# An edge stage in which ScalarE makes every second group of one-hots and one relu in eight is split in two parts

## The chip, the core and the metric

The kernel runs on one core of a Trainium2 chip. The metric is device time in microseconds (us) of one execution, the median over several. The engines are named as in the profile: PE (TensorE matmul), PEld (its weight loads), DVE (VectorE), ACT (ScalarE), POOL (GpSimd) and SP (SyncE). Each runs its own instructions in the order in which they are written, and waits on semaphores that the others count up.

## What is computed

Two graph layers over 3125 nodes of 256 features and 50000 edges, sorted by target node. The change touches the message part of the first one:

```python
msg_input = jnp.concatenate([node_i, node_j, edge_features], axis=-1)
h = jax.nn.relu(msg_input @ mW1 + mb1)          # 50000 x 512
messages = h @ mW2 + mb2
aggregated = jax.ops.segment_sum(messages, i_idx, num_segments=node_features.shape[0])
```

The kernel sums `h` over the edges of each node first and multiplies by `mW2` afterwards. So the edge stage makes `h` for every edge and adds it up per target node.

## The kernel before

The edge stage (`edge_mlp`) goes over 220 pairs of tiles, a tile being 128 edges. Four tiles (two pairs) form a group `q`, whose rows come in one DMA. There are 110 groups and four buffers `oh` for their one-hots. For a pair `p` the steps are:

- **one_hots** (DVE, L1192, once for a group): `oh` = (iota == row's own target position), 128 edges by 4 x 128 nodes, fp32r.
- **turn** (PE, L1063 and L1066): four transposes, of the two one-hots and of the two tiles' edge features, into PSUM.
- **turned, turned_e** (ACT, L1153 and L1155): copies of those to SBUF.
- **edge** (PE, L1076 and L1078): per tile three matmuls of 512 columns, the edge features' weights and two fp32r products of `turned` with the target side `A`.
- **pre** (DVE `add_target`, L1205): the 1024 columns of the pair plus `brow`, the source side's rows, which POOL gathers by indirect DMA (L1037), four pairs ahead.
- **whole** and **upper** (ACT, L1161 and L1165): the relu of the first tile in full fp32, and of the second tile rounded to fp32r.
- **lower** (DVE `lower_part`, L1213): what the rounding left of the second tile's relu.
- **node** (PE, L1087, L1089, L1091): one-hot times relu, summed in one PSUM bank: the first tile as an fp32 matmul (`whole`, which the trace shows as two records), the second as two fp32r matmuls (`upper`, `lower`).
- **sums** (DVE `add_pair`, L1223): the bank is added to the running sums of the node block.

All loops are written by hand, one round `i` for a pair. In round `i` PE does turn(i), edge(i-1), node(i-3); ACT does turned(i), then whole and upper of pair i-2; DVE does in even rounds one_hots of the group that follows, then pre(i-1), lower(i-2), sums(i-4). Two PSUM buffers each stand behind turn, edge and node, so node(p) waits for sums(p-2), and pre(p) for edge(p). Every fourth sums is preceded by a load of registers (`pair_at`).

POOL also copies two columns of each group (L1034) and, once in eight pairs, adds a bias row to a residual (L1045).

Of the kernel before, what the change touches and what calls it, by code (L numbers as in the profile page):

```python
# [5 lines left out]
P = 128  # L6
ALU = mybir.AluOpType
ACT = mybir.ActivationFunctionType
# [11 lines left out]
HID = 512  # L20
# [924 lines left out]
def edge_mlp(nc, io, dr, keep):  # L945


    with ExitStack() as stack:
# [3 lines left out]
        GRP = 4  # L952
        QUADS = NT // LC
        OHQ = 4
        WHOLE, SPLIT = 3, 2
        rows = g.sb("rows", [P, LCS, LC, ROW])
        rows_i = rows[:, :, :, :].rearrange("p s t w -> p (s t w)").bitcast(I32).rearrange(
            "p (s t w) -> p s t w", s=LCS, t=LC)
# [9 lines left out]
        whole = g.sb("hid_whole", [P, WHOLE, HID])  # L968
        upper = g.sb("hid_upper", [P, SPLIT, HID], F32R)
        lower = g.sb("hid_lower", [P, SPLIT, HID], F32R)  # L970
        ub2 = g.sb("ub2", [P, D])
        iota_i = g.sb("iota_cw_i", [P, CW], I32)
        ends_after = g.sb("ends_after", [P, NW])
        pair_m = g.sb("pair_m", [P, KP])
        col_f = brow[:, 0:2, :].rearrange("p s n -> p (s n)")[:, 0:2 * NT].rearrange("p (q t) -> p q t", q=2)
# [6 lines left out]
        cols_copied = g.sem("cols_copied")  # L982
        rows_in = [g.sem(f"rows_in{n}") for n in range(LCS)]
        b_in = [g.sem(f"b_in{n}") for n in range(BR)]
        oh_ready = g.sem("oh_ready2")
        turn_done = g.sem("turn_done")
        turn_copied = g.sem("turn_copied")
# [2 lines left out]
        whole_ready = g.sem("whole_ready")  # L990
        upper_ready = g.sem("upper_ready")
        lower_ready = g.sem("lower_ready")
        node_done = g.sem("node_done")
        sums_ready = g.sem("sums_ready")
        ub_in = g.sem("ub_in")
# [57 lines left out]
        def _(pe):  # L1053
# [2 lines left out]

            def turn(p):
                q, j = divmod(2 * p, LC)
                pe.wait_ge(oh_ready, q + 1)
                if p >= 2:  # L1060
                    pe.wait_ge(turn_copied, p - 1)
                for n in range(2):
                    nc.tensor.transpose(pT[p % 2][:, n * P:(n + 1) * P], oh_upper[:, q % OHQ, j + n, :, 1],  # L1063
                                        keep.ident16[:, :])
                for n in range(2):
                    last = nc.tensor.transpose(pT[p % 2][0:EW, (2 + n) * P:(3 + n) * P],  # L1066
                                               rows16[:, q % LCS, j + n, 4:4 + EW], keep.ident16[:, :])
                last.then_inc(turn_done, 1)
# [13 lines left out]
            def node(p):  # L1082
                q, j = divmod(2 * p, LC)
                if p >= 2:
                    pe.wait_ge(sums_ready, p)
                pe.wait_ge(whole_ready, p + 1)
                mm(pN[p % 2][:, :], oh[:, q % OHQ, j, :].bitcast(F32), whole[:, p % WHOLE, :], start=True, stop=False)  # L1087
                pe.wait_ge(upper_ready, p + 1)
                mm(pN[p % 2][:, :], oh[:, q % OHQ, j + 1, :], upper[:, p % SPLIT, :], start=False, stop=False)  # L1089
                pe.wait_ge(lower_ready, p + 1)  # L1090
                mm(pN[p % 2][:, :], oh[:, q % OHQ, j + 1, :], lower[:, p % SPLIT, :], start=False, stop=True  # L1091
                   ).then_inc(node_done, 1)
# [52 lines left out]

        @block.scalar
        def _(act):
            for i in range(PAIRS + 2):
                if i < PAIRS:
                    act.wait_ge(turn_done, i + 1)  # L1150
                    if i >= 2:
                        act.wait_ge(edge_done, i - 1)
                    nc.scalar.activation(turned[:, i % 2, :], pT[i % 2][:, 0:2 * P], ACT.Copy,  # L1153
                                         accum_out=keep.pair_deg[:, i:i + 1])
                    nc.scalar.copy(turned_e[:, i % 2, :], pT[i % 2][0:EW, 2 * P:4 * P]).then_inc(turn_copied, 1)  # L1155
                p = i - 2
                if p >= 0:
                    act.wait_ge(pre_ready, p + 1)
                    if p >= WHOLE:
                        act.wait_ge(node_done, p - WHOLE + 1)  # L1160
                    nc.scalar.activation(whole[:, p % WHOLE, :], pre[:, p % 2, 0:HID], ACT.Relu  # L1161
                                         ).then_inc(whole_ready, 1)
                    if p >= SPLIT:
                        act.wait_ge(node_done, p - SPLIT + 1)
                    nc.scalar.activation(upper[:, p % SPLIT, :], pre[:, p % 2, HID:2 * HID], ACT.Relu  # L1165
                                         ).then_inc(upper_ready, 1)
            act.wait_ge(edge_done, PAIRS)
            act.wait_ge(lists_done, 1)
            for m in range(KP):
                size = min(P, PAIRS - m * P)  # L1170
                nc.scalar.copy(keep.degT[0:size, m, :], pT32[0][0:size, m * P:(m + 1) * P]).then_inc(lists_copied, 1)
            act.wait_ge(lists_done, 2)
            full, size = KT - 1, NT - (KT - 1) * P
            for q in range(2):
                nc.scalar.copy(keep.turned_full(q),
                               pE[1][:, q * HID:q * HID + full * P].rearrange("p (m k) -> p m k", m=full)
                               ).then_inc(lists_copied, 1)
                nc.scalar.copy(keep.turned(q, full)[0:size, :], pE[1][0:size, q * HID + full * P:q * HID + KT * P]
                               ).then_inc(lists_copied, 1)
            act.wait_ge(lists_copied, KP + 4)  # L1180

        @block.vector
        def _(dve):
# [12 lines left out]
            def add_target(p):  # L1196
                dve.wait_ge(edge_done, p + 1)
                for t in (2 * p, 2 * p + 1):
                    dve.wait_ge(b_in[t % BR], 16 * (t // BR + 1))
                if p >= 2:  # L1200
                    dve.wait_ge(whole_ready, p - 1)
                    dve.wait_ge(upper_ready, p - 1)
                    dve.wait_ge(lower_ready, p - 1)
                at_row = (2 * p) % BR
                v.tensor_tensor(pre[:, p % 2, :], pE[p % 2][:, :],  # L1205
                                brow[:, at_row:at_row + 2, :].rearrange("p t n -> p (t n)"), ALU.add
                                ).then_inc(pre_ready, 1)

            def lower_part(p):
                dve.wait_ge(upper_ready, p + 1)  # L1210
                if p >= SPLIT:
                    dve.wait_ge(node_done, p - SPLIT + 1)
                v.scalar_tensor_tensor(out=lower[:, p % SPLIT, :], in0=pre[:, p % 2, HID:2 * HID], scalar=0.0,  # L1213
                                       in1=upper[:, p % SPLIT, :].bitcast(F32), op0=ALU.max, op1=ALU.subtract
                                       ).then_inc(lower_ready, 1)

            def add_pair(p):
                if p % GRP == 0:
# [29 lines left out]

            one_hots(0)
            for i in range(PAIRS + 5):  # L1250
                if i % 2 == 0 and i // 2 + 1 < QUADS:
                    one_hots(i // 2 + 1)
                if 0 <= i - 1 < PAIRS:
                    add_target(i - 1)
                if 0 <= i - 2 < PAIRS:
                    lower_part(i - 2)
                if 0 <= i - 4 < PAIRS:
                    add_pair(i - 4)
# [907 lines left out]
```

## Time and profile before

| | |
|---|---|
| median of 3 runs | 2204.57 us (2203.4 to 2211.0) |
| the profiled execution's own time | 2206.97 us, of it span 2205.3 us |
| edge stage in the trace | from 676 us to some 1385 us |
| busy share of the span | PE 84%, DVE 71%, POOL 56%, ACT 36% |

The rows are read in this way: a timeline row has the start and the duration of an instruction in us, its engine, line and operation, and in square brackets the idle time ahead of it with the instruction that ended the idle time. As instructions overlap at their ends, the step from one start to the next is often shorter than the duration.

### The profile page before, as it was taken

How to read it: one execution, taken by the hardware profiler on the slowest of the kernel's cores; microseconds unless marked ns; L12 is line 12 of the kernel's file. 1: busy time of each engine (PE TensorE's matmuls, PEld its weight loads, DVE VectorE, ACT ScalarE, POOL GpSimd, SP SyncE). 2: the span in 40 equal slices, each digit the busy share in tenths (PEclk: the TensorE clock that was granted, in tenths of full speed). 3: DMA queues.
4: the chain of work that ended last, by engine and by line, in shares of the span. 5: the costliest groups of instructions: out<-in, count | busy, mean ns of one | idle time of the engine just before them, and what ended most of it. 6: DMA issues, size and time to landing. Idle time of an engine off the chain costs nothing. (4 is left out here: it accounts for less than half of the span.)

```text
span 2205.3 us, 34941 instructions
## 1 busy us (share of the span) xinstructions
PE 1861.3 (84%) x9004; PEld 1263.2 (57%) x9005; DVE 1560.3 (71%) x4664; ACT 798.8 (36%) x1975; POOL 1228.6 (56%) x1468
## 2 busy tenths in 40 slices
PE   3466676646655999999999999899998999999999
PEld 2244444433333555555555555577775788888887
DVE  8655656556565898988889988899997635335443
ACT  0112112112122555555555555566667213112100
POOL 4564665656656777777777776799997600000000
PEclk6576776777777999999999999999998999999999
DMA  5011111111114666666666668622225333333333
GB/s 154 26 47 42 43 44 42 48 43 47 40 45 133 186 183 183 184 187 185 183 182 187 186 180 161 185 83 75 72 74 155 115 115 115 115 115 115 115 115 102
DMA packets 181291, 254.03 MB, mean 115 GB/s; under 512 B 28876, under 2 KB 144265, under 8 KB 181098
## 3 DMA queue, kind: packets, MB, share of 16 engines
q0 software_dynamic: 48048, 126.51, 21.4%
q1 hardware_dynamic: 104408, 102.03, 15.5%
q10 hardware_dynamic: 28642, 23.25, 3.3%
q8 instruction: 81, 1.33, 0.3%
q14 instruction: 112, 0.92, 0.1%
HBM read 202.22 MB, written 49.37 MB: 114 GB/s over the span
## 5 line engine op out<-in xcount | busy, mean ns | idle before, releaser
L1037 POOL DMA_INDIRECT brow<-B_rows,rows x440 | 457.8, 1041 | 185.1 <-issue 96.5
L393 POOL DMA_INDIRECT src_list<-ring,ring_row x392 | 383.7, 979 | 262.5 <-DVE ring L642 151.0
L1994 PE MATMUL pO<-F,y 128*128 128x512 f32 x1728 | 431.9, 404 | 4.2 <-DVE y L1805 2.7
L1994 PEld LDWEIGHTS pO<-F,y 128*128 128x128 f32 x1728 | 327.3, 190 | 79.0 <-DVE y L1805 3.6
L1360 POOL TENSOR_SCALAR src_oh<-iota,src_s 128x128 bf16<-128x128 bf16 x426 | 277.0, 666 | 34.5 <-PE pC L1510 18.2
L852 PE MATMUL pP<-U,upto 128*128 128x182 bf16 x385 | 59.0, 318 | 243.1 <-DVE posf L612 226.4
L1087 PE MATMUL pNode<-hid_whole,oh 128*128 128x512 f32 x440 | 235.7, 618 | 28.4 <-DVE sums L1223 22.4
L612 DVE CUSTOM_DVE_ANT_0 junk<-pP,U 128x182 bf16<-128x182 f32 x392 | 109.3, 340 | 182.9 <-remote 178.8
L1153 ACT ACTIVATE turned<-pC 128x256 fp32r<-128x256 bf16 x220 | 84.4, 384 | 307.3 <-PE pC L1066 284.6
L852 PEld LDWEIGHTS pP<-U,upto 128*128 128x128 bf16 x385 | 41.7, 125 | 257.4 <-DVE posf L612 229.3
L1376 DVE TENSOR_SCALAR dst_oh<-iota_cw,dst_s 128x458 bf16<-128x458 f16 x568 | 183.0, 370 | 0.9 <-PE pC L1510 0.7
L1089 PE MATMUL pNode<-hid_upper,oh 128*128 128x512 f32 x220 | 176.5, 802 | 0.0
L1510 PE MATMUL pC<-dst_oh,src_oh 128*128 128x458 bf16 x568 | 161.6, 364 | 17.5 <-SPq L1465 12.0
L1205 DVE TENSOR_TENSOR pre<-pC,brow 128x1024 f32<-128x1024 f32 x110 | 134.6, 1223 | 55.3 <-PE pC L1078 34.7
L1078 PE MATMUL pC<-A,turned 128*128 x440 | 168.6, 494 | 0.0
L1078 PE MATMUL pSU<-A,turned 128*128 x440 | 168.4, 494 | 0.0
L1223 DVE SCALAR_TENSOR_TENSOR sums<-sums,going_on,pNode 128x512 f32 x220 | 163.0, 741 | 3.7 <-PE pNode L1091 1.2
L1213 DVE SCALAR_TENSOR_TENSOR hid_lower<-pre,hid_upper 128x512 fp32r<-128x512 f32 x220 | 157.9, 718 | 0.5 <-ACT hid_upper L1165 0.5
L1205 DVE TENSOR_TENSOR pre<-pSU,brow 128x1024 f32<-128x1024 f32 x110 | 134.3, 1221 | 26.4 <-PE pSU L1078 15.3
L1801 DVE CAST F<-raw 128x512 fp32r<-128x512 uint16 x324 | 130.9, 445 | 30.5 <-PE pO L1994 30.5
L1161 ACT ACTIVATE hid_whole<-pre 128x512 f32<-128x512 f32 x220 | 139.8, 635 | 7.1 <-DVE pre L1205 4.9
L442 ACT ACTIVATE part_u<-pT,ub 128x128 f32<-128x128 f32 x100 | 28.5, 367 | 300.7 <-remote 300.7
(309 smaller groups left out, 3534.0 us busy)
## 6 DMA issues: line engine op xcount, KB each, us to landing
raw<-C_rows SPq DMA_DIRECT2D x54, 768.0 KB, 4.5
C_rows<-c_rows ACTq DMA_DIRECT2D x175, 114.5 KB, 1.8
raw_first<-C_rows SPq DMA_DIRECT2D x18, 768.0 KB, 4.4
rows<-src_list SPq DMA_DIRECT2D x110, 100.0 KB
brow<-B_rows,rows POOLq DMA_INDIRECT x440
U_parts<-part_u SPq DMA_DIRECT2D x25, 256.0 KB
B_rows<-bst SPq DMA_DIRECT2D x25, 256.0 KB
src_list<-ring,ring_row POOLq DMA_INDIRECT x392
```

What stands on the lines that cost most here:

```text
L393: nc.gpsimd.indirect_dma_start(dr.src_list[:, :, :].rearrange("p t w -> (p t) w"), bass.IndirectOffsetOnAxis(ap=ring_row[:, k % RING, t:t ...
L1037: nc.gpsimd.indirect_dma_start(brow[:, t % BR, :], None, dr.B, bass.IndirectOffsetOnAxis(ap=rows_i[:, m % LCS, j, 1:2], axis=0)).then_inc( ...
L1078: last = mm(to, turned[:, p % 2, n * P:(n + 1) * P], keep.A[:, 2 * HID + k * HID:][:, bass.ds(at[p], HID)], start=False, stop=(k == 1))
L1087: mm(pN[p % 2][:, :], oh[:, q % OHQ, j, :].bitcast(F32), whole[:, p % WHOLE, :], start=True, stop=False)
L1089: mm(pN[p % 2][:, :], oh[:, q % OHQ, j + 1, :], upper[:, p % SPLIT, :], start=False, stop=False)
L1205: v.tensor_tensor(pre[:, p % 2, :], pE[p % 2][:, :], brow[:, at_row:at_row + 2, :].rearrange("p t n -> p (t n)"), ALU.add).then_inc(pre_re ...
L1213: v.scalar_tensor_tensor(out=lower[:, p % SPLIT, :], in0=pre[:, p % 2, HID:2 * HID], scalar=0.0, in1=upper[:, p % SPLIT, :].bitcast(F32), ...
L1223: v.scalar_tensor_tensor(out=keep.sums[:, bass.ds(at[p], HID)], in0=keep.sums[:, bass.ds(at[max(p - 1, 0)], HID)], scalar=keep.going_on[:, ...
L1360: nc.gpsimd.tensor_scalar(src_oh[:, s % SLOTS, :], keep.iota16[:, :], src_s[:, s:s + 1], None, ALU.is_equal).then_inc(src_ready, 1)
L1376: v.tensor_scalar(dst_oh[:, s % SLOTS, :], iota_cw[:, :], dst_s[:, s:s + 1], None, ALU.is_equal).then_inc(dst_ready, 1)
L1510: mm(pC[:, bass.ds(at[s % GRP], CW)], src_oh[:, s % SLOTS, :], dst_oh[:, s % SLOTS, :], start=False, stop=False, skip_group_check=True).th ...
L1994: last = mm(pO[m % 2][half][:, :], y[:, win, part, half * P:(half + 1) * P], F[:, n % FS, :], start=(win == 0 and part == 0), stop=False)
```

## The change

- Groups 0, 2, 4 and so on keep their one-hots from DVE, which now makes them in the rounds with i mod 4 = 2 only. Those of the odd groups come from ACT. In rounds with i mod 4 = 0, behind `turned_e`, it writes for each of the four tiles the distance |position - iota| (`Abs`, 128 columns, the position as a per-partition operand). Behind `upper` it makes relu(1 - distance) over all four (512 columns). The distances of whole numbers are whole, so this gives the same ones and zeros. A semaphore `oh_own` takes the place of `oh_ready` for those groups.
- In pairs with p mod 4 = 3 the first tile's relu is treated as the second's: ACT rounds it to fp32r (`upper_a`), DVE makes the rest (`lower_part_a`), and PE has two fp32r matmuls in the place of the fp32 one.
- `whole` has two buffers instead of three, and the integer iota that the stage needs once lies in `pre`.

```diff
-        WHOLE, SPLIT = 3, 2
+        WHOLE, SPLIT = 2, 2
+        BOTH = 4
...
-        iota_i = g.sb("iota_cw_i", [P, CW], I32)
+        iota_i = pre[:, 1, 0:CW].bitcast(I32)
...
             def turn(p):
                 q, j = divmod(2 * p, LC)
-                pe.wait_ge(oh_ready, q + 1)
+                if q % 2:
+                    pe.wait_ge(oh_own, (LC + 1) * (q // 2 + 1))
+                else:
+                    pe.wait_ge(oh_ready, q // 2 + 1)
...
+                if p % BOTH == BOTH - 1:
+                    pe.wait_ge(upper_a_ready, p // BOTH + 1)
+                    mm(pN[p % 2][:, :], oh[:, q % OHQ, j, :], upper_a[:, :], start=True, stop=False)
+                    pe.wait_ge(lower_a_ready, p // BOTH + 1)
+                    mm(pN[p % 2][:, :], oh[:, q % OHQ, j, :], lower_a[:, :], start=False, stop=False)
+                else:
+                    pe.wait_ge(whole_ready, p - p // BOTH + 1)
...
+            def distances(q):
+                act.wait_ge(rows_in[q % LCS], 16 * (q // LCS + 1))
+                if q >= OHQ:
+                    act.wait_ge(node_done, 2 * (q - OHQ) + 2)
+                for t in range(LC):
+                    nc.scalar.activation(oh[:, q % OHQ, t, :], keep.iota[:, :], ACT.Abs,
+                                         bias=rows[:, q % LCS, t, 0:1], scale=-1.0).then_inc(oh_own, 1)
+
+            def own_one_hots(q):
+                act.wait_ge(oh_own, (LC + 1) * (q // 2) + LC)
+                nc.scalar.activation(oh[:, q % OHQ, :, :], oh[:, q % OHQ, :, :].bitcast(F32), ACT.Relu,
+                                     bias=keep.ones[:, 0:1], scale=-1.0).then_inc(oh_own, 1)
...
+                later = i // 2 + 1
+                if i % 4 == 0 and later < QUADS:
+                    distances(later)
...
+                if i % 4 == 0 and later < QUADS:
+                    own_one_hots(later)
...
+            def lower_part_a(p):
+                dve.wait_ge(upper_a_ready, p // BOTH + 1)
+                if p >= BOTH:
+                    dve.wait_ge(node_done, p - BOTH + 1)
+                v.scalar_tensor_tensor(out=lower_a[:, :], in0=pre[:, p % 2, 0:HID], scalar=0.0,
+                                       in1=upper_a[:, :].bitcast(F32), op0=ALU.max, op1=ALU.subtract
+                                       ).then_inc(lower_a_ready, 1)
...
-                if i % 2 == 0 and i // 2 + 1 < QUADS:
+                if i % 4 == 2 and i // 2 + 1 < QUADS:
                     one_hots(i // 2 + 1)
                 if 0 <= i - 1 < PAIRS:
                     add_target(i - 1)
                 if 0 <= i - 2 < PAIRS:
+                    if (i - 2) % BOTH == BOTH - 1:
+                        lower_part_a(i - 2)
                     lower_part(i - 2)
```

What follows shows the instructions of one engine in their order, with the semaphores that each waits for. `L1223 ISA` (after: `L1270 ISA`) is the wait and register step ahead of sums; `TENSOR_LOAD pair_at` is the load of registers.

DVE in mid-stage, from an even round to the next even one, before:

```order
L1192 TENSOR_TENSOR oh<-iota,rows 128x512 [waits node_done,rows_in3]
L1205 TENSOR_TENSOR pre<-pSU,brow 128x1024 [waits whole_ready,upper_ready,b_in7,lower_ready,b_in6,edge_done]
L1213 SCALAR_TENSOR_TENSOR hid_lower<-pre,hid_upper 128x512 [waits node_done,upper_ready]
L80 TENSOR_LOAD pair_at
L1223 ISA [waits sums_ready,node_done]
L1223 SCALAR_TENSOR_TENSOR sums<-sums,going_on,pNode0 128x512
L1205 TENSOR_TENSOR pre<-pC,brow 128x1024 [waits whole_ready,upper_ready,b_in1,lower_ready,b_in0,edge_done]
L1213 SCALAR_TENSOR_TENSOR hid_lower<-pre,hid_upper 128x512 [waits node_done,upper_ready]
L1223 ISA [waits sums_ready,node_done]
L1223 SCALAR_TENSOR_TENSOR sums<-sums,going_on,pNode1 128x512
L1192 TENSOR_TENSOR oh<-iota,rows 128x512 [waits node_done,rows_in0]
```

The same rounds after (i mod 4 = 0, 1 and the start of 2):

```order
L1244 TENSOR_TENSOR pre<-pSU,brow 128x1024 [waits whole_ready,upper_ready,b_in7,lower_ready,b_in6,edge_done]
L1252 SCALAR_TENSOR_TENSOR hid_lower<-pre,hid_upper 128x512 [waits node_done,upper_ready]
L80 TENSOR_LOAD pair_at
L1270 ISA [waits sums_ready,node_done]
L1270 SCALAR_TENSOR_TENSOR sums<-sums,going_on,pNode0 128x512
L1244 TENSOR_TENSOR pre<-pC,brow 128x1024 [waits whole_ready,upper_ready,b_in1,lower_ready,b_in0,edge_done]
L1260 SCALAR_TENSOR_TENSOR hid_lower_a<-pre,hid_upper_a 128x512 [waits node_done,upper_a_ready]
L1252 SCALAR_TENSOR_TENSOR hid_lower<-pre,hid_upper 128x512 [waits node_done,upper_ready]
L1270 ISA [waits sums_ready,node_done]
L1270 SCALAR_TENSOR_TENSOR sums<-sums,going_on,pNode1 128x512
L1229 TENSOR_TENSOR oh<-iota,rows 128x512 [waits node_done,rows_in0]
```

The one-hots at the head of the round with i mod 4 = 0 are gone, and the round behind it has the extra part ahead of its sums, followed at once by the one-hots that stay.

ACT in mid-stage, a round with i mod 4 = 0, before:

```order
L1153 ACTIVATE turned,pair_deg<-pC 128x256 [waits edge_done,turn_done]
L1155 COPY turned_e<-pC 96x256
L1161 ACTIVATE hid_whole<-pre 128x512 [waits node_done,pre_ready]
L1165 ACTIVATE hid_upper<-pre 128x512 [waits node_done]
L1153 ACTIVATE turned,pair_deg<-pC 128x256 [waits edge_done,turn_done]
```

That round and the next after:

```order
L1182 ACTIVATE turned,pair_deg<-pC 128x256 [waits edge_done,turn_done]
L1184 COPY turned_e<-pC 96x256
L1169 ACTIVATE oh<-iota,rows 128x128 [waits node_done,rows_in1]
L1169 ACTIVATE oh<-iota,rows 128x128 x3
L1196 ACTIVATE hid_whole<-pre 128x512 [waits node_done,pre_ready]
L1200 ACTIVATE hid_upper<-pre 128x512 [waits node_done]
L1174 ACTIVATE oh<-oh,ones 128x512 [waits oh_own]
L1182 ACTIVATE turned,pair_deg<-pC 128x256 [waits edge_done,turn_done]
L1184 COPY turned_e<-pC 96x256
L1194 ACTIVATE hid_upper_a<-pre 128x512 [waits node_done,pre_ready]
```

Four distances stand between the copies and the relus of the round, and the one-hots' relu behind them.

PE in mid-stage, the node step of a pair with p mod 4 = 3 and what stands around it, before:

```order
L1076 MATMUL pSU<-we_rows,turned_e 128x512
L1078 MATMUL pSU<-A,turned 128x512 x2
L1087 MATMUL pNode<-hid_whole,oh 128x512 [waits whole_ready,sums_ready]
L1089 MATMUL pNode<-hid_upper,oh 128x512 [waits upper_ready]
L1091 MATMUL pNode<-hid_lower,oh 128x512 [waits lower_ready]
```

The same place after:

```order
L1085 MATMUL pSU<-we_rows,turned_e 128x512
L1087 MATMUL pSU<-A,turned 128x512 x2
L1097 MATMUL pNode<-hid_upper_a,oh 128x512 [waits upper_a_ready,sums_ready]
L1099 MATMUL pNode<-hid_lower_a,oh 128x512 [waits lower_a_ready]
L1105 MATMUL pNode<-hid_upper,oh 128x512 [waits upper_ready]
L1107 MATMUL pNode<-hid_lower,oh 128x512 [waits lower_ready]
L1072 MATMUL pC<-ident,oh 128x128 [waits turn_copied,oh_own]
```

The fp32 matmul is replaced by two fp32r ones; the first of them waits for the sums, as the fp32 one did.

## Rows read from the trace of the kernel before

**Rows 1.** Window: length; busy us (count) of PE, PEld, DVE, ACT, POOL; clock; DMA share; GB/s

```profile
900.00:1000.00 100.00, 97.09 (x448) 55.55 (x448) 90.21 (x113) 56.79 (x161) 74.19 (x85) 1.00 0.67 185
```

**Rows 2.** Timeline of PE, one pair and its neighbours in mid-stage

```profile
1014.31 0.38 PE L1076 MATMUL pC<-we_rows,turned_e 96*128 96x512 bf16 x1
...
1015.71 1.04 PE L1087 MATMUL pNode<-hid_whole,oh 128*128 128x512 f32 x2
...
1016.82 0.39 PE L1091 MATMUL pNode<-hid_lower,oh 128*128 128x512 f32 x1
1017.05 0.29 PE L1063 MATMUL pC<-ident,oh 128*128 128x128 bf16 x2
...
1017.28 0.38 PE L1076 MATMUL pSU<-we_rows,turned_e 96*128 96x512 bf16 x1
...
1018.65 1.02 PE L1087 MATMUL pNode<-hid_whole,oh 128*128 128x512 f32 x2
```

**Rows 3.** Timeline of DVE at the same place

```profile
1014.09 0.68 DVE L1213 SCALAR_TENSOR_TENSOR hid_lower<-pre,hid_upper 128x512 fp32r<-128x512 f32 x1
1014.82 0.75 DVE L1223 SCALAR_TENSOR_TENSOR sums<-sums,going_on,pNode 128x512 f32 x1
1015.90 1.23 DVE L1205 TENSOR_TENSOR pre<-pC,brow 128x1024 f32<-128x1024 f32 x1 [0.34 <-PE pC L1078]
1017.05 0.68 DVE L1213 SCALAR_TENSOR_TENSOR hid_lower<-pre,hid_upper 128x512 fp32r<-128x512 f32 x1
1017.65 0.74 DVE L1223 SCALAR_TENSOR_TENSOR sums<-sums,going_on,pNode 128x512 f32 x1
1018.30 0.68 DVE L1192 TENSOR_TENSOR oh<-iota,rows 128x512 fp32r<-128x512 f32 x1
1018.91 1.22 DVE L1205 TENSOR_TENSOR pre<-pSU,brow 128x1024 f32<-128x1024 f32 x1
```

**Rows 4.** Timeline of ACT at the same place

```profile
1014.51 0.38 ACT L1153 ACTIVATE turned<-pC 128x256 fp32r<-128x256 bf16 x1 [1.18 <-PE pC L1066]
...
1015.14 0.64 ACT L1161 ACTIVATE hid_whole<-pre 128x512 f32<-128x512 f32 x1
1015.67 0.62 ACT L1165 ACTIVATE hid_upper<-pre 128x512 fp32r<-128x512 f32 x1
1017.55 0.38 ACT L1153 ACTIVATE turned<-pC 128x256 fp32r<-128x256 bf16 x1 [1.26 <-PE pC L1066]
```

**Rows 5.** Line L1091 from 746 to 1300 us: count, duration in ns, first and last start

```profile
L1091 PE MATMUL pNode<-hid_lower,oh x177: 387/397/398, 746.9 to 1298.7; 128*128 128x512 f32 x177
```

**Rows 6.** Timelines where POOL's bias row falls beside lower: DVE, POOL, PE

```profile
1003.70 1.22 DVE L1205 TENSOR_TENSOR pre<-pC,brow 128x1024 f32<-128x1024 f32 x1 [0.32 <-PE pC L1078]
...
1007.68 0.73 POOL L1045 TENSOR_TENSOR resid<-resid,ub 128x256 f32<-128x256 f32 x1
...
1007.87 1.10 DVE L1213 SCALAR_TENSOR_TENSOR hid_lower<-pre,hid_upper 128x512 fp32r<-128x512 f32 x1
1008.90 0.73 DVE L1223 SCALAR_TENSOR_TENSOR sums<-sums,going_on,pNode 128x512 f32 x1
...
1009.69 1.13 PE L1087 MATMUL pNode<-hid_whole,oh 128*128 128x512 f32 x2
...
1011.12 0.29 PE L1063 MATMUL pC<-ident,oh 128*128 128x128 bf16 x2
```

**Rows 7.** Timelines at a late pre: PE, DVE, PE

```profile
996.08 0.82 PE L1078 MATMUL pC<-A,turned 128*128 x2
...
997.91 1.23 DVE L1205 TENSOR_TENSOR pre<-pC,brow 128x1024 f32<-128x1024 f32 x1 [1.26 <-PE pC L1078]
...
1000.45 1.12 PE L1087 MATMUL pNode<-hid_whole,oh 128*128 128x512 f32 x2 [0.54 <-DVE sums L1223]
```

**Rows 8.** Groups by line and form, ACT: with and without a per-partition operand

```profile
L1877 ACT ACTIVATE y<-h_g,dis 128x256 fp32r<-128x256 f32 x75 | 38.1, 510 | 21.0 <-PE pO L1994 19.2
...
L1918 ACT ACTIVATE h_g<-tmp 128x256 f32<-128x256 f32 x48 | 20.0, 417 | 130.2 <-DVE tmp L1827 130.2
```

More of the change, by code:

```diff
@@ L970, in edge_mlp @@
         lower = g.sb("hid_lower", [P, SPLIT, HID], F32R)
+        upper_a = g.sb("hid_upper_a", [P, HID], F32R)
+        lower_a = g.sb("hid_lower_a", [P, HID], F32R)
         ub2 = g.sb("ub2", [P, D])
-        iota_i = g.sb("iota_cw_i", [P, CW], I32)
+        iota_i = pre[:, 1, 0:CW].bitcast(I32)
         ends_after = g.sb("ends_after", [P, NW])
@@ L984, in edge_mlp @@
         b_in = [g.sem(f"b_in{n}") for n in range(BR)]
+        oh_own = g.sem("oh_own")
         oh_ready = g.sem("oh_ready2")
@@ L992, in edge_mlp @@
         lower_ready = g.sem("lower_ready")
+        upper_a_ready = g.sem("upper_a_ready")
+        lower_a_ready = g.sem("lower_a_ready")
         node_done = g.sem("node_done")
@@ L1085, in node @@
                     pe.wait_ge(sums_ready, p)
-                pe.wait_ge(whole_ready, p + 1)
-                mm(pN[p % 2][:, :], oh[:, q % OHQ, j, :].bitcast(F32), whole[:, p % WHOLE, :], start=True, stop=False)
+                if p % BOTH == BOTH - 1:
[5 more added lines that the diff above has]
+                    pe.wait_ge(whole_ready, p - p // BOTH + 1)
+                    mm(pN[p % 2][:, :], oh[:, q % OHQ, j, :].bitcast(F32), whole[:, p % WHOLE, :],
+                       start=True, stop=False)
                 pe.wait_ge(upper_ready, p + 1)
@@ L1160, in _ @@
                         act.wait_ge(node_done, p - WHOLE + 1)
-                    nc.scalar.activation(whole[:, p % WHOLE, :], pre[:, p % 2, 0:HID], ACT.Relu
-                                         ).then_inc(whole_ready, 1)
+                    if p % BOTH == BOTH - 1:
+                        nc.scalar.activation(upper_a[:, :], pre[:, p % 2, 0:HID], ACT.Relu).then_inc(upper_a_ready, 1)
+                    else:
+                        nc.scalar.activation(whole[:, p % WHOLE, :], pre[:, p % 2, 0:HID], ACT.Relu
+                                             ).then_inc(whole_ready, 1)
                     if p >= SPLIT:
@@ L1199, in add_target @@
                     dve.wait_ge(b_in[t % BR], 16 * (t // BR + 1))
+                if p == 1:
+                    dve.wait_ge(consts, KT + 2)
                 if p >= 2:
-                    dve.wait_ge(whole_ready, p - 1)
+                    dve.wait_ge(whole_ready, p - 1 - (p - 1) // BOTH)
                     dve.wait_ge(upper_ready, p - 1)
```

## The prediction

> **What bounds the kernel now.** I read the windows of the edge stage first. In mid-stage PE is busy 97 us of 100 at a granted clock of 1.00, DVE 90, ACT 57 and POOL 74 [rows 1]. So PE looks like the bound. The timelines show how much room there is beside it. A dense pair on PE is a node step of 1.34 us (1015.71 to 1017.05), a turn of 0.23 and an edge of 1.37 (1017.28 to 1018.65), together 2.94 us [rows 2]. On DVE a round is pre 1.15, lower 0.60, sums 0.65, and 0.61 for one-hots in every second round [rows 3]. That is 2.40 or 3.01 us, 2.70 in the mean. DVE idles little, and the round with one-hots is already longer than PE's pair.
>
> The two engines also form a loop, and I take this loop and not a busy share for the bound. An edge that starts at 1014.31 lets pre start at 1015.90, 1.59 later, where DVE waited for it [rows 2, 3]. Sums start 1.75 after pre (1.15 + 0.60), and a node step that waits for sums starts 0.79 after these (1008.90 to 1009.69) [rows 6]. From pre to that node it is 2.54, which the row of a late pre repeats (997.91 to 1000.45) [rows 7]. From a node's start to the pre of the next round it is 1.34 + 0.23 + 1.59 = 3.16. Once round the loop is 5.70 for two pairs, against 5.88 for two pairs on PE. So DVE may be 0.18 us late, and what is later stops PE.
>
> It is late often. Line L1091 comes 177 times in 551.8 us, 3.135 us a pair [rows 5]. That is 0.195 above 2.94, or 43 us over 220 pairs. Two kinds of lateness show. POOL's bias row, once in eight pairs, stretches a lower that falls beside it to 1.10 [rows 6]: sums start 1.03 behind it instead of 0.60, 0.43 late, of which 0.25 passes the slack. At up to 25 places this is 6 us. For the rest, 37 us, rows 7 are typical: the edge's record ends at 996.90, and pre, which waits for it, starts at 997.91, 1.0 later. What holds it the trace doesn't show.
>
> **The change, part by part.** Times are us from the start of pre in a round with i mod 4 = 0; round 0, 1, 2 or 3 is i mod 4.
>
> *PE.* The fp32 matmul gives way to two fp32r ones. One such step is 0.23 (lower to turn, 1016.82 to 1017.05 [rows 2]), so four make a node of 0.94 instead of 1.34. PE saves 0.40 once in four pairs.
>
> *DVE.* One call of one-hots goes (0.61), one part `lower_a` of lower's form comes (0.60). The sum is the same, but the places are not. The one-hots go from round 0, which had 0.54 us of waiting to put them in. The new part stands in round 1 ahead of lower and sums, and the one-hots that stay follow at once in round 2. Behind `lower_a` wait lower, sums, the one-hots and pre, and PE's node waits for sums.
>
> *ACT.* A distance over 128 columns isn't in the trace. A 256-column form without a per-partition operand takes 417 ns, with one 510 [rows 8], and 512 columns take 640 [rows 4]: 0.87 ns a column, so about 0.40 us. Two neighbours overlap by some 0.1 (1015.14 to 1015.67 is 0.53 for a row of 0.64 [rows 4]): 0.30 from start to start, 1.20 for four. Bounds are 0.15 each (128 of 512 columns at 0.53) and 0.40 (no overlap). I take 0.30, from the nearest row with such an operand. The relu over 512 columns with the operand is 0.73. ACT has 1.26 us idle in a round [rows 4], so 1.9 us in four rounds fit.
>
> This work is hidden but for one place. ACT's relus of round 0 come behind the distances: turn starts 1.82 ahead of pre, turned 0.50 later (1017.05 to 1017.55 [rows 2, 4]), the relus 0.63 after it, now 1.83 after it. Upper ends at -1.82 + 0.50 + 1.83 + 0.53 + 0.62 = 1.66, and lower, which stood at 1.15, starts at 1.66. The one-hots are ready at 2.4; PE's turn that needs them comes at 4.5, so that wait has 2 us of cover. The Trainium skill (ScalarE: Activation LUTs, Rules for kernel authors) says to do relu, max and add on VectorE and not on ScalarE. By that rule the move would lose 1.3 us a group (1.93 less 0.61), 73 us over 55. The rows give ACT the idle time for nearly all of it, and I charge only the late lower.
>
> *The other edits* (two buffers of `whole`, the iota in `pre`) cost nothing: ACT's `whole` of pair i-2 needs node(i-4), which stands ahead of turn(i) on PE, and ACT waits for that turn anyway. Lost, that cover costs no more than the 1.26 us in which ACT idles.
>
> *Four pairs, step by step.* Sums carry 0.13 more in round 0 for the register load (1014.09 to 1014.82 is 0.73 [rows 3]). A node that has waited takes 1.43 (1009.69 to 1011.12 [rows 6]).
> - Round 0: lower 1.66, sums 2.39, DVE free 3.04. The node of round 1 starts at 2.39 + 0.79 = 3.18 (PE alone: 2.72).
> - Round 1: pre 3.04 (by the edge: 2.94), `lower_a`, lower, sums at 3.04 + 2.35 = 5.39, DVE free 6.04. The node of round 2 starts at 6.21, where PE by itself would be too.
> - Round 2: one-hots to 6.65, pre 6.65 (by the edge: 6.43), sums 8.40. The node of round 3 starts at 9.19. PE, after the short node, would be there at 6.21 + 0.94 + 1.60 = 8.75. So the 0.40 that PE saved is waited away.
> - Round 3: DVE has caught up. The next round 0 starts its pre at 9.19 + 1.43 + 0.23 + 1.59 = 12.44.
>
> Four pairs take 12.44 instead of 11.76, +0.68. Over 54 fours (the first belongs to the start-up) that is +37 us. With distances of 0.15 nothing is late in round 0 and the sum is 12.34, +31 us. With 0.40 pre of round 1 comes at 3.44 and the sum is 12.84, +58 us.
>
> *What this takes in.* Now DVE is idle in round 3, and some lateness of before lies there. A pre late by 1.0 in round 3 delays the next four by about 0.2, in round 0 by 0.45, in rounds 1 and 2 by 0.8 to 0.9. Before, 0.8 of it passed in any round. POOL's bias row follows the start of pre of pair 8m+4, a round 1, by 3.98 us (1003.70 to 1007.68 [rows 6]). Counted from 3.04 that is 7.0 to 7.8, beside round 2's pre and not beside a lower. I take off all of the 6 us and half of the 37: 24 us. Bounds are none and all 43.
>
> *The sum.* 2206.97 us, the profiled execution's own time, + 37 - 24 = 2220. The median of the runs shown is 2.4 below that execution, so the forecast is 2218 us, 0.6% slower, with a range of its own of 2206 to 2235.
>
> **The rivals.**
> - *PE's saving comes through.* If PE bounds the stage, 0.40 in 54 fours are 22 us: 2183. For it: PE is busy 97 of 100 us, and DVE's total doesn't grow [rows 1]. Against it: node waits for sums within 0.18 us already. It decides at round 2: pre would have to start at 6.2 or earlier, not at 6.65, or sums would have to be needed later than two pairs on. Chance 0.18.
> - *All lateness is taken in.* The stage settles at the loop's own 12.44: 37 - 43 = -6, 2199 us. For it: DVE's free time ahead of the next round 0, 12.44 less 11.45, is as long as the lateness of rows 7. A second way to this case is that DVE's total alone sets the pace, busy 90 us of 100 [rows 1] and unchanged by the change (0.61 against 0.60): 2205. The Trainium skill (Perfetto Trace Analysis, Identifying Performance Opportunities) would have it so: it judges VectorE by its occupancy and TensorE not by matmul time but by flops and the busy time of weight loads, here 56 us of 100, so that DVE is the engine to relieve. Chance of both 0.26 (2194 to 2213).
> - *Nothing is taken in, or the distances take 0.40.* 37 to 58 us more: 2242 to 2262. For it: rounds 1 and 2 have less slack than any round before. Chance 0.12.
> - That the change doesn't do what it says would be a table load on ACT ahead of each distance; none stands in the order of instructions, and I give it no share.
>
> **How the numbers follow.** The forecast has 0.44, the rivals 0.18, 0.26 and 0.12. About 0.5% (11 us) is what a measurement of this kernel can tell from no change. Below 2193.5 lies the first rival, 0.18. Within 0.5% lie the second and some 0.06 of the forecast, 0.32. The rest is slower, 0.50. The range reaches from 2190, in which all lateness and some of PE's saving are gone, to 2243, in which nothing is taken in, and leaves out most of the first rival and part of the third. As cases on both sides have weight: the forecast alone is 2206 to 2235.
>
> **What the profile after would show.** The start of `lower_a` and lower 0.60 apart in round 1; DVE without a gap from pre of round 1 to sums of round 2; PE waiting for sums ahead of the node of round 3, by about 0.4; DVE idle ahead of pre in the next round 0; four starts of L1107 (lower's matmul) some 12.4 to 12.7 apart. Distances 0.30 apart show ACT's price. It is wrong if PE has no wait for sums in round 3, or if fours without any late pre take less than 11.8.

## The result, and the profile after

The changed kernel takes 2238.7 us (median; 2234.6 to 2240.0), the kernel before 2205.9 beside it. The ratio is 1.0145, with a 95% interval of 1.0128 to 1.0162: 33 us slower, where the forecast's sum (37 less 24) was 13 us slower. The profiled span is 2237.3 us against 2205.3.

The same window as in [rows 1], with the same columns:

```profile
900.00:1000.00 100.00, 91.15 (x430) 52.36 (x429) 84.52 (x107) 67.16 (x190) 68.09 (x80) 1.00 0.65 177
```

The granted clock is the same 1.00. PE and DVE are both less busy (97 and 90 before), so neither became the bound by its total. The count of lower's matmul, which answers to [rows 5]:

```profile
L1107 PE MATMUL pNode<-hid_lower,oh x169: 387/397/398, 746.8 to 1298.4; 128*128 128x512 f32 x169
```

That is 551.6 / 168 = 3.283 us a pair, 13.13 per four pairs, against 3.135 and 12.54. The timeline of DVE shows four rounds, to be read beside [rows 3]:

```profile
1004.80 1.23 DVE L1244 TENSOR_TENSOR pre<-pSU,brow 128x1024 f32<-128x1024 f32 x1 [0.91 <-issue]
1006.39 0.69 DVE L1252 SCALAR_TENSOR_TENSOR hid_lower<-pre,hid_upper 128x512 fp32r<-128x512 f32 x1 [0.37 <-ACT hid_upper L1200]
1007.84 0.75 DVE L1270 SCALAR_TENSOR_TENSOR sums<-sums,going_on,pNode 128x512 f32 x1 [0.75 <-issue]
1008.50 1.22 DVE L1244 TENSOR_TENSOR pre<-pC,brow 128x1024 f32<-128x1024 f32 x1
1009.64 0.68 DVE L1260 SCALAR_TENSOR_TENSOR hid_lower_a<-pre,hid_upper_a 128x512 fp32r<-128x512 f32 x1
1010.24 0.68 DVE L1252 SCALAR_TENSOR_TENSOR hid_lower<-pre,hid_upper 128x512 fp32r<-128x512 f32 x1
1010.84 0.74 DVE L1270 SCALAR_TENSOR_TENSOR sums<-sums,going_on,pNode 128x512 f32 x1
1011.50 0.70 DVE L1229 TENSOR_TENSOR oh<-iota,rows 128x512 fp32r<-128x512 f32 x1
1012.12 1.21 DVE L1244 TENSOR_TENSOR pre<-pSU,brow 128x1024 f32<-128x1024 f32 x1
...
1014.51 1.21 DVE L1244 TENSOR_TENSOR pre<-pC,brow 128x1024 f32<-128x1024 f32 x1
...
1017.90 1.23 DVE L1244 TENSOR_TENSOR pre<-pSU,brow 128x1024 f32<-128x1024 f32 x1 [0.92 <-PE pSU L1087]
```

The next round 0 starts 13.10 after this one; the forecast's four pairs were 12.44. Round 0 differs: lower starts 1.59 after pre, as forecast (1.66), but sums start 3.04 after it and not 2.39. The page puts 0.75 of idle DVE ahead of sums down to "issue". ACT's timeline of the same round:

```profile
1004.04 1.28 ACT L1169 ACTIVATE oh<-iota,rows 128x128 fp32r<-128x128 f32 x4
1005.22 0.62 ACT L1196 ACTIVATE hid_whole<-pre 128x512 f32<-128x512 f32 x1
1005.74 0.62 ACT L1200 ACTIVATE hid_upper<-pre 128x512 fp32r<-128x512 f32 x1
1006.26 0.71 ACT L1174 ACTIVATE oh<-oh,ones 128x512 fp32r<-128x512 f32 x1
```

Four distances hold `whole` back by 1.18 (forecast 1.20), and their relu takes 0.71 (0.73). Upper ends at 1006.36, and sums start 1.48 later. Between the two stands DVE's register load of five block numbers (a TENSOR_LOAD in `add_pair`), which has no row. It is so in the whole stage: of DVE's waits from 746 to 1300 us (us in total, times, longest) the first is

```profile
DVE sums L1270 <- issue: 32.3, 42, 1.1
```

That is 0.77 a time, once in four pairs. In the kernel before the load stood at the same place. ACT's upper and DVE's pre of that round, beside [rows 3]:

```profile
1012.71 0.62 ACT L1165 ACTIVATE hid_upper<-pre 128x512 fp32r<-128x512 f32 x1
1012.95 1.22 DVE L1205 TENSOR_TENSOR pre<-pSU,brow 128x1024 f32<-128x1024 f32 x1 [0.21 <-PE pSU L1078]
```

Upper ended at 1013.33 there and sums began at 1014.82, 1.49 later. But upper was done in the first half of pre, so the load ran under pre and lower, and only 0.13 of it showed. PE's timeline has the short node, 0.99 from first product to turn:

```profile
1008.64 1.13 PE L1102 MATMUL pNode<-hid_whole,oh 128*128 128x512 f32 x2 [0.92 <-issue]
...
1011.68 0.46 PE L1097 MATMUL pNode<-hid_upper_a,oh 128*128 128x512 f32 x1
...
1012.67 0.29 PE L1072 MATMUL pC<-ident,oh 128*128 128x128 bf16 x2
...
1014.64 1.13 PE L1102 MATMUL pNode<-hid_whole,oh 128*128 128x512 f32 x2 [0.18 <-DVE sums L1270]
```

Its saving (1.34 less 0.99, so 0.35) is waited away, ahead of the nodes at 1008.64 (0.92) and 1014.64 (0.18).

### The profile page after: what moved, and what is told of

It is laid out like the page before. It is cut to its first block and busy times, and to the rows that moved or that the text cites. A ratio compares the mean times of both kernels' runs of the same rounds, so it can differ in the third digit from the quotient of the medians.

```text
span 2237.3 us, 35272 instructions
## 1 busy us (share of the span) xinstructions
PE 1851.8 (83%) x9004; PEld 1256.2 (56%) x9005; DVE 1550.4 (69%) x4664; ACT 891.6 (40%) x2250; POOL 1215.9 (54%) x1468
## 5 line engine op out<-in xcount | busy, mean ns | idle before, releaser
L1043 POOL DMA_INDIRECT brow<-B_rows,rows x440 | 442.0, 1005 | 230.4 <-DVE pre L1244 149.0
L1102 PE MATMUL pNode<-hid_whole,oh 128*128 128x512 f32 x330 | 180.8, 630 | 61.6 <-DVE sums L1270 34.0
L1270 DVE SCALAR_TENSOR_TENSOR sums<-sums,going_on,pNode 128x512 f32 x220 | 162.5, 739 | 41.0 <-issue 40.6
L1252 DVE SCALAR_TENSOR_TENSOR hid_lower<-pre,hid_upper 128x512 fp32r<-128x512 f32 x220 | 150.3, 683 | 20.8 <-ACT hid_upper L1200 20.1
L1105 PE MATMUL pNode<-hid_upper,oh 128*128 128x512 f32 x220 | 153.3, 697 | 0.0
L1200 ACT ACTIVATE hid_upper<-pre 128x512 fp32r<-128x512 f32 x220 | 137.0, 623 | 0.0
```

Source lines behind the costliest of these rows:

```text
L1043: nc.gpsimd.indirect_dma_start(brow[:, t % BR, :], None, dr.B, bass.IndirectOffsetOnAxis(ap=rows_i[:, m % LCS, j, 1:2], axis=0)).then_inc( ...
L1270: v.scalar_tensor_tensor(out=keep.sums[:, bass.ds(at[p], HID)], in0=keep.sums[:, bass.ds(at[max(p - 1, 0)], HID)], scalar=keep.going_on[:, ...
```

## The experiments

Times are medians; ratios are to the kernel before on the same chip. Rates are per pair from the count of lower's matmul, as above.

**One part at a time.** Theory: the place of the distances makes lower late, and the load behind it is bare. Rival: the split part of lower in round 1 costs it.

The load earlier:

```diff
+                if 0 <= i - 4 < PAIRS and (i - 4) % GRP == 0:
+                    blocks(i - 4)
                 if 0 <= i - 1 < PAIRS:
                     add_target(i - 1)
...
             def add_pair(p):
-                if p % GRP == 0:
-                    ...
```

> The changed kernel with one move: DVE's load of the registers (once in four rounds) stands ahead of pre instead of between lower and sums. Theory of the load: it takes some 1.45 us from the moment lower's waits are met, lay beside pre before, and lies bare now that lower waits for ACT's late relus; moved, sums of round 0 come 0.66 us earlier, four pairs take 12.44 us instead of 13.10, 54 fours give 36 us: 2203 us, if no lateness of other kinds comes back. Theory of the split (the cost is lower_a ahead of sums, whatever the load does): four pairs stay at 13.1, 2238 us. Theory of a pace (something outside the loop allows no more than about 3.13 us a pair, which is what the late pres of before were): four pairs of 12.5, 2207 us, with late pres in the trace again.

2233.6 us, 1.013 (1.0106 to 1.0154), 3.292 a pair. The load did what was expected: DVE's timeline has sums 0.61 behind lower. But the pre of round 2 is now late in each four:

```profile
1005.27 0.69 DVE L1252 SCALAR_TENSOR_TENSOR hid_lower<-pre,hid_upper 128x512 fp32r<-128x512 f32 x1 [0.36 <-ACT hid_upper L1200]
1005.88 0.74 DVE L1271 SCALAR_TENSOR_TENSOR sums<-sums,going_on,pNode 128x512 f32 x1
...
1009.64 0.70 DVE L1229 TENSOR_TENSOR oh<-iota,rows 128x512 fp32r<-128x512 f32 x1
1011.18 1.23 DVE L1244 TENSOR_TENSOR pre<-pSU,brow 128x1024 f32<-128x1024 f32 x1 [0.84 <-PE pSU L1087]
```

Its edge started at 1008.33, so by the forecast's 1.59 it was due at 1009.92; it came 1.26 later, and for 0.84 of that DVE was idle. Late pres like that of [rows 7], hardly seen after the change, were back, and most of the gain was lost.

The distances behind upper, no split, and the split alone:

```diff
-                if i % 4 == 0 and later < QUADS:
-                    distances(later)
                 p = i - 2
...
                 if i % 4 == 0 and later < QUADS:
+                    distances(later)
                     own_one_hots(later)
```

> The changed kernel with one move: ACT's four distances stand behind upper, not ahead of whole. Theory of the load: upper is early again, so the load is hidden again and lower isn't late; four pairs take 12.34 us, 2198 us. Theory of the split: 13.1 and 2238 us, since lower_a stands where it stood. Theory of a pace: not under 12.5, 2207 us.

2209.6 us, 1.0029 (1.0015 to 1.0043), 3.149 a pair.

```diff
-        BOTH = 4
+        BOTH = 4096
```

> The changed kernel without its second part: every first relu stays whole in fp32, no upper_a and lower_a; ACT's one-hots stay as they are. Theory of the load: round 0 alone still holds PE (node of round 1 at 3.83 us instead of 2.72), four pairs take 12.96 us instead of 13.10: 2231 us. Theory of the split: the cost goes with it, 2206 us or less, since DVE then has 0.6 us less work in four pairs than before.

2232.9 us, 1.0128 (1.0104 to 1.0152).

```diff
-                if i % 4 == 2 and i // 2 + 1 < QUADS:
+                if i % 2 == 0 and i // 2 + 1 < QUADS:
                     one_hots(i // 2 + 1)
```

(with ScalarE's one-hots taken out)

> The changed kernel without its first part: all one-hots by DVE, in every second round, ACT makes none; the fourth pairs are split. Theory of the load: ACT's relus are early, the load is hidden, four pairs take 12.34 us although DVE has more work than in any other kernel here: 2198 us. Theory of the split: the whole cost stays, 2238 us or, with one more call of one-hots in four rounds, up to 2265 us. Theory of a pace: 12.5, 2207 us.

2200.7 us, 0.9984 (0.9972 to 0.9997). So the split costs nothing, and without it the changed kernel is nearly as slow as with it. With one call moved the ratio falls from 1.0145 to 1.0029. The theory on the place holds. But e2 stops 12 us short of what the loop gives by itself (2198), and why pres are late is open.

**What makes pres late?** Suspects were TensorE's register load, the gathered bytes and the loop.

```diff
-                if i % GRP == 0 and 0 < i < PAIRS:
-                    at.update(blocks_of(nc, pe, keep.pair_at, i, min(GRP, PAIRS - i)))
+                if i % 16 == 0 and 0 < i < PAIRS:
+                    at.update(blocks_of(nc, pe, keep.pair_at, i, min(16, PAIRS - i)))
```

> The kernel before, with TensorE's register load taking 16 pairs at a time where it took 4; VectorE's stays as it was. What is open: the pres that start about 1 us late with no gap in TensorE's rows (37 us in all in the kernel before). Theory P: they stem from TensorE's register load, which stands between a node and the next turn once in four rounds; with a quarter of the loads a quarter of the lateness is left: 2204 - 28 = about 2176 us. Theory G: they stem from the gathered bias rows and their traffic; nothing changes: 2204 us. Theory L: they are made by the loop itself (which engine is late for which); nothing changes either, 2204 us.

2206.9 us, 1.0002 (0.9985 to 1.0019). With the early load as well:

> The changed kernel with VectorE's register load moved ahead of the pre (as in the earlier run, 2233.6 us) and TensorE's register load taking 16 pairs at a time. That earlier run had one late pre in every four rounds, 1.26 us late. Theory P: three of four of these go, 55 x 0.75 x 1.2 = 50 us less than 2233.6, at most: between 2184 and 2210 us, depending on what the rounds behind were waiting for. Theories G and L: 2233 us again.

2231.6 us, 1.0102. Theory P falls.

```diff
-                    brow[:, t % BR, :], None, dr.B,
+                    brow[:, t % BR, 0:HID // 2], None, dr.B.rearrange("r (h n) -> (r h) n", h=2),
```

> The kernel before, but each gathered bias row is half as long, and the half is added to both halves of the edge's result: the first half of the row is wrong for half the columns, so part of the computation is replaced; all engines have the same instructions over the same shapes, only half the gathered bytes move. Theory G (late pres come from the gathers' traffic or their arrival): the 37 us go, 2204 - 37 = about 2167 us. Theories P and L: 2204 us, within 6.

2206.1 us, 0.999 (0.997 to 1.0011). It isn't the bytes.

Another order, with the relu of the distances a round later, `lower_a` behind sums, and the load early:

```diff
+                if i % 4 == 1 and (i + 3) // 2 < QUADS:
+                    distances((i + 3) // 2)
+                if i % 4 == 2 and i // 2 + 1 < QUADS:
+                    own_one_hots(i // 2 + 1)
...
-                if i % 4 == 2 and i // 2 + 1 < QUADS:
+                if i % 4 == 0 and i // 2 + 1 < QUADS:
                     one_hots(i // 2 + 1)
```

> The change laid out in another order: distances of a group start behind the last relu of a round and not ahead of the first, their own relu comes one round later; VectorE's one-hots stand in the first round of four, lower_a behind the sums and its product last in the node; VectorE's register load ahead of the pre. Loop theory: the rounds then need 11.45 us per four pairs where the kernel before needs 12.54 with its lateness: 2204 - 55 x 1.09 = about 2145 to 2155 us if no pre is late; 2185 us if the late pres stay as in the kernel before (37 us). If something outside the loop sets a pace of 3.13 us a pair: 2200 us.

2203.0 us, 0.997 (0.9958 to 0.9983): the fastest order here, but far from 2150. The diffs of e1 and e2 together gave no more:

> The changed kernel with both cures: the distances behind the second relu (2209.6 us alone) and VectorE's register load ahead of the pre (2233.6 us alone). Loop theory: about 12.3 us per four pairs, 2195 us. If something sets a pace of 3.13 us a pair outside the loop, and no order helps against it: 2203 us.

2208.6 us, 1.0000 (0.9986 to 1.0014). So slack in the loop doesn't seem to be what is missing. Less work on DVE tries it outright:

```diff
-                    one_hots(i // 2 + 1)
+                    if i // 2 + 1 < OHQ:
+                        one_hots(i // 2 + 1)
```

> The kernel before with VectorE's one-hots made for the first four groups only and used again for all others (so the one-hots are wrong): VectorE has 0.61 us less in every second round, TensorE, ScalarE and GpSimd have what they had. Theory L: the loop's slack per two pairs grows from 0.18 to 0.79 us, nothing is late any more, TensorE's 2.94 us a pair: 2204 - 43 = about 2161 us. Theories T and G2: 2204 us, within 6.

2213.2 us, 1.0025 (1.0011 to 1.0039). Theory L falls. Taking the gathers away does it:

```diff
-                if t >= BR:
-                    pool.wait_ge(pre_ready, (t - BR) // 2 + 1)
-                nc.gpsimd.indirect_dma_start(
+                if t < BR:
+                    nc.gpsimd.indirect_dma_start(
...
-                    dve.wait_ge(b_in[t % BR], 16 * (t // BR + 1))
+                    dve.wait_ge(b_in[t % BR], 16)
```

> The kernel before with the bias rows of the first eight tiles gathered and used for every pair (so these rows are wrong for the later tiles): GpSimd issues no gather after the eighth, and no pre waits for one. What is open are the late pres, 37 us in the kernel before. Theory G2 (they come from the gathers: their issue, their ring of eight rows, or a port that GpSimd shares): they go, 2204 - 37 = about 2167 us, less if the add of the bias rows hurts less as well. Theory L (the loop over VectorE and TensorE with 0.18 us of slack per two pairs, which any small lateness uses up): 2204 us. Theory T (TensorE takes 3.13 us a pair and not the 2.94 of its rows, so it falls behind its rows until it catches up): 2204 us.

2162.0 us, 0.9798 (0.977 to 0.9827). Lower's matmul, from 746 to 1300 us:

```profile
L1090 PE MATMUL pNode<-hid_lower,oh 128*128 128x512 f32 x188 | 74.4, 396 | 0.0
```

It starts from 746.1 to 1299.9: 2.961 a pair, 0.174 less than before, 38 us over 220. Three ways are left by which gathers can do it: their lead, a wait for their landing, or their being issued. Room for five pairs ahead:

```diff
-        BR = 8
+        BR = 10
...
-        WHOLE, SPLIT = 3, 2
+        WHOLE, SPLIT = 2, 2
```

> The kernel before with room for ten gathered bias rows where it has eight, so that GpSimd's gathers may run five pairs ahead of the pres and not four; to make room the first relu has two buffers, not three, and the table of column numbers lies in a pre. Taking the gathers away had given 2162 us. Theory R (the ring: a pre frees two rows, the gather into them is issued behind it, and its landing takes so long that four pairs of lead hardly cover it): with a fifth pair the late pres go, about 2165 us. Theory S (GpSimd's issuing itself, about 1.3 us a gather with its pauses, sets the pace): 2204 us. Theory M (gathers in flight disturb the others, by traffic or ports): 2204 us.

2197.4 us, 1.0061 (1.0044 to 1.0078). This run, e13 and e14 come from a chip on which the kernel before takes 2184.1 us; between chips the rates are compared. Its control, with BR = 8 and the rest of that diff:

> The ring of eight rows as in the kernel before, with the two small changes that the ring of ten had needed (two buffers for the first relu, the table of column numbers in a pre). If these two cost what the ring of ten was slower by: 1.006 of the kernel before on the same chip, and the longer ring brought nothing. If they cost nothing: 1.000, and it was the longer ring that cost 13 us.

2210.3 us, 1.0009 (0.9992 to 1.0026). Theory R falls: more lead doesn't help. Gathers that no pre waits for (GpSimd and SyncE still do, and the ring has six rows):

```diff
+                to = t if t < BR else 2 + (t - 2) % (BR - 2)
...
-                for t in (2 * p, 2 * p + 1):
-                    dve.wait_ge(b_in[t % BR], 16 * (t // BR + 1))
+                for t in (0, 1):
+                    dve.wait_ge(b_in[t], 16)
...
-                at_row = (2 * p) % BR
+                at_row = 0
```

> The kernel before with every gather issued as it was, but into rows that nobody reads: each pre adds the bias rows of the first two tiles (wrong for all later pairs) and waits for no gather. Theory W (a late pre waits for its own gather to land): 2165 us, as without gathers. Theory M (gathers that are issued or in flight make the other engines late, whether their rows are waited for or not): as the kernel before on this chip, 2204 us where that is 2204.

2219.0 us, 1.0042 (1.0026 to 1.0058). The longest of DVE's waits there, from 746 to 1300 us:

```profile
DVE pre L1212 <- PE pSU L1085: 37.9, 66, 3.1
```

Theory W falls: a late pre doesn't wait for its own rows. What the 10 us more come from isn't shown. The same bytes without GpSimd, as plain transfers of 128 rows that lie one behind the other:

```diff
-                nc.gpsimd.indirect_dma_start(...)
+            def target(t):
+                if t >= BR:
+                    sp.wait_ge(pre_ready, (t - BR) // 2 + 1)
+                b = t % (NPAD // P)
+                sp.dma_start(brow[:, t % BR, :], dr.B[b * P:(b + 1) * P, :]).then_inc(b_in[t % BR], 16)
```

> The kernel before with each gather of 128 rows replaced by a plain transfer of 128 rows one behind the other, issued by SyncE at the same waits (so the bias rows are wrong): the same bytes in flight to the same places, GpSimd issues nothing. If the issuing by GpSimd is what makes the others late: about 2165 us. If it is the bytes in flight, or a landing that comes late: 2204 us.

2163.9 us, 0.9784 (0.9767 to 0.9801). Its window beside [rows 1]:

```profile
900.00:1000.00 100.00, 99.74 (x472) 58.90 (x470) 93.40 (x118) 58.97 (x167) 6.86 (x20) 1.00 0.60 194
```

DVE's waits from 746 to 1300 us (us in total, times, longest):

```profile
DVE pre L1214 <- PE pC L1087: 30.6, 74, 0.5
DVE pre L1214 <- PE pSU L1087: 4.0, 16, 0.3
```

And those of the kernel before:

```profile
DVE pre L1205 <- PE pC L1078: 25.8, 43, 1.5
DVE pre L1205 <- PE pSU L1078: 14.0, 32, 0.9
DVE pre L1205 <- remote: 8.1, 4, 2.3
```

As many GB/s move (194 against 185), POOL is busy 7 us of 100 and not 74, and no pre waits longer than 0.5. So neither the wait (e15) nor the bytes (e6, e16) make pres late; the indirect gathers as GpSimd issues them do. Whether it is GpSimd's work for them or the way in which such a transfer moves 128 scattered rows these runs don't separate, as e16 changed both.

Nor is it VectorE alone that is late. In the round of [rows 7] ScalarE's copy is late too:

```profile
995.24 0.28 PE L1066 MATMUL pC<-ident,rows 128*96 128x128 bf16 x2
996.40 0.39 ACT L1153 ACTIVATE turned<-pC 128x256 fp32r<-128x256 bf16 x1 [1.94 <-PE pC L1066]
```

The turn ends at 995.52 and the copy starts 0.88 later; 0.04 is usual. From 746 to 1300 us the timelines can be searched for starts that come over 0.4 behind the end of all matmuls, relus and instructions of their own engine that they wait for. The kernel before has 27 such pres and 24 such copies, e2 has 4 and 43, e1 33 and 40. The kernels without gathers (e9) and with SyncE's transfers (e16) have none, and the changed kernel has one pre and no copy. Where PE waits for DVE's sums in the kernel before, 39 times, it starts 0.06 behind at most. So what comes late are handovers from PE, to both engines. Whether PE ends late or its signal arrives late isn't shown.

**The edit's own price, without gathers.** Gathers taken away from the changed kernel, from the early load, and from the other order, as in e9:

> The changed kernel with the bias rows of the first eight tiles gathered and used for every pair (so they are wrong for later tiles). Theory: in the changed kernel the loop over late upper, late lower and the register load is longer than the gathers' pace (3.28 us a pair against 3.13), so no gather delays it: about 2235 us still, that is 72 us above the 2162 us that the kernel before takes without gathers; that difference is the edit's full price, 1.34 us per four pairs, of which the gathers' pace hides 43. Rival: the gathers cost the changed kernel as much as the one before: 2238 - 45 = 2193 us.

2216.6 us, 1.0154 (1.0137 to 1.0171) on the faster chip; 3.274 a pair, as the changed kernel has with gathers (3.283).

> The changed kernel with VectorE's register load ahead of the pre, and with the bias rows of the first eight tiles used for every pair (wrong for later tiles), so that GpSimd issues no gathers that could make pres late. The changed kernel without gathers took 3.27 us a pair (13.10 per four) with the load behind the late relu. Load theory (the load costs 0.66 per four pairs there): 12.44 us per four pairs, 3.11 a pair, 36 us less than without the move, which is about the time of the kernel before with its gathers (ratio 1.00 where that takes 2205). Rival (the load cost little, as the early load alone brought only 5 us): 3.26 a pair, ratio 1.013.

2188.5 us, 0.9925 (0.9902 to 0.9949). The two counts in the same window, 747.9 to 1298.0 and 746.6 to 1298.7 us:

```profile
L1106 PE MATMUL pNode<-hid_lower,oh x169: 387/397/398, 747.9 to 1298.0; 128*128 128x512 f32 x169
```

```profile
L1106 PE MATMUL pNode<-hid_lower,oh x180: 387/396/398, 746.6 to 1298.7; 128*128 128x512 f32 x180
```

3.274 and 3.084 a pair, 13.10 and 12.34 per four: the load costs 0.76 per four pairs, 41 us over 54.

> The other order of the change (2203.0 us) with the bias rows of the first eight tiles used for every pair (wrong for later tiles). Loop theory: it needs 11.45 us per four pairs once no gather holds it, where the kernel before without gathers needs 11.76: 2162 - 54 x 0.31 = about 2145 us. Rival: the split and ScalarE's one-hots bring nothing even then: 2162 us or more.

2162.1 us, 0.9903 (0.9886 to 0.9919); 2.992 a pair, not 2.86. The rival holds: even without late pres this order isn't faster than the kernel before (2.961). The bias row stretches 22 of its lowers and none of e9's, but its fours without such a lower aren't shorter than e9's either (11.89 against 11.85).

With gathers in, e8 is the fastest version, 0.3% ahead of the kernel before; the split alone is 0.16% ahead.

## Why the prediction was half right

- **Direction and the way to the loss** held: the loop bounds the changed kernel, PE's saving is waited away, distances ahead of the relus make lower late. The distances (0.295 each), the late lower (1.59 against 1.66), `lower_a` 0.60 ahead of lower, the unbroken DVE from pre of round 1 to sums of round 2, and the idle DVE ahead of round 0 are as written. PE's wait ahead of round 3's node is 0.18, not 0.4, and the one ahead of round 1's is 0.92, not 0.46. Four starts of lower's matmul are 13.1 apart, not 12.4 to 12.7.
- **The step that failed is "Sums carry 0.13 more in round 0 for the register load".** The 0.13 was read where the load ran under pre. Behind a late upper it is bare: 0.76 per four pairs [e18 against e13], 0.63 more than charged, 34 us. The rest of the sum for four pairs was good: 12.44 less 0.13 is 12.31, and e18, in which the load is hidden, has 12.34.
- **"I take off all of the 6 us and half of the 37" failed too.** Gathers cost the changed kernel 3.283 - 3.274 a pair, 2 us, where they cost the kernel before 38. So some 36 us went, not 24. Nor did they go as forecast, by idle DVE in round 3 that takes lateness in: there is hardly any lateness left to take in, one late pre and no late copy. Why the same gathers disturb this order so little and e1's so much isn't shown; that the term had the right sign was luck as far as its reason goes.
- Put together: without gathers the edit costs 3.274 - 2.961 = 0.313 a pair, 1.25 per four, 68 us over 54 fours; less the 36 that went, 32. Measured: 33. This is bookkeeping and no proof, as the same rates make both sides. The two errors had opposite signs.
- **The rivals.** That PE's saving comes through (2183) is out. The second was right that nearly all the lateness goes, but not on the 12.44 that it took for the loop; its other way, VectorE's total as the pace, is out, as e10 took 0.61 per two pairs off DVE and the time didn't fall. The third's 0.40 for a distance is out. The Trainium skill's rule on relu, max and add (ScalarE: Activation LUTs, Rules for kernel authors), 73 us by the forecast's working, lies near the 68 without gathers, but not for its reason: e2 leaves all these operations on ScalarE and, with gathers in, loses 5 us of the 33. Their place cost the rest there; without gathers e2's order wasn't run.
- "What holds it the trace doesn't show", on the late pres, was true; that they come with GpSimd's gathers needed a run without them. By what the gathers delay the handovers stays open. Only a small part can be a longer lower: its mean is 718 ns before, where the bias row stretches 19 of 220, and 682 without gathers, where it stretches none; that is 8 us in 220 pairs. (The Trainium skill, GPSIMD Engine Reference, Specifications, names VectorE instructions with two SBUF inputs as contending with GpSimd; lower is one, and beside the bias row its 1.10 [rows 6] agrees, beside gathers it doesn't show.)

## What to carry to other kernels

Before work is put ahead of an instruction that another engine waits for, look at what has no row in that engine's queue behind the wait: a register load is nearly free under a long operation and dear behind a late wait. Price an edit also with other sources of lateness taken away: here the kernel before lost to gathers what the changed one didn't, and that hid half of the edit's cost. If one engine's instructions start late for no reason in the rows, take away candidates one by one, the wait, the bytes and the issuing apart, and look whether other engines that wait for the same one are late as well.

## What was not expected of the hardware

- A register load of five words from SBUF: some 1.48 us pass from the release of the wait ahead of it to the start of the operation behind it, with no row of its own. From lower's start to sums it is 1.45, and 0.61 once the load is moved (e1), so 0.84 of it is the load's. (The Trainium skill, DMA: Bandwidth & Descriptors, Latency and other measured facts, gives about 0.6 us as the floor of such a load. The 0.84 lies above it, so the trace agrees.)
- 440 indirect gathers of 128 rows, issued on GpSimd, cost the stage 38 us by the rates and 46 by the times (e9), about 0.1 us each, also when no pre waits for them (e15), while the same bytes by SyncE cost 7 us by the rates and 2 by the times (e16 against e9). What VectorE and ScalarE take over from TensorE starts late, about 1 us at a time.
